# Attention products of probabilities and values issued in two pieces of two heads

## The diff under test

A step's products of probabilities and values are issued in two pieces: heads 0 and 1 ("P") behind the first pair of score and maximum, heads 2 and 3 ("X") behind the third. The waits stand before the first piece, and the count of finished steps rises behind the second.

```diff
-            if (len(scores) == 2 or not scores) and 0 <= p - LAG < NE and ("X", (p - LAG,)) not in items:
+            if len(scores) == 3 and 0 <= p - LAG < NE and ("P", (p - LAG,)) not in items:
+                items.append(("P", (p - LAG,)))
+            if (len(scores) == 1 or not scores) and 0 <= p - LAG < NE and ("X", (p - LAG,)) not in items:
+                if ("P", (p - LAG,)) not in items:
+                    items.append(("P", (p - LAG,)))
                 items.append(("X", (p - LAG,)))
         if not items and 0 <= p - LAG < NE:
-            items.append(("X", (p - LAG,)))
+            items += [("P", (p - LAG,)), ("X", (p - LAG,))]
...
-            def values(k):
+            def values(k, heads):
...
+                if heads[0] == 0:
+                    if b % SUP == 0:
+                        pe.wait_ge(vg_ready, g * NS + b // SUP + 1)
+                    if b >= SUP * s:
+                        pe.wait_ge(masked, sum(1 for _, t, c in STEPS[:k + 1] if c >= SUP * t))
+                    if b == 0:
+                        pe.wait_ge(po_read, BLOCKS.index((g, s)) + 1)
+                    pe.wait_ge(exp_done, (k + 1) * G)
-                for h in range(G):
+                for h in heads:
                     last = pe.matmul(po[h * R:(h + 1) * R, off:W], vg[:, b, h, :],
                                      probs[k % NPS][:, h, off:W], start=(b == 0), stop=(b == SUP * (s + 1) - 1))
-                last.then_inc(pv_done, 1)
+                if heads[-1] == G - 1:
+                    last.then_inc(pv_done, 1)
...
+                    if kind == "P":
+                        values(args[0], (0, 1))
                     if kind == "X":
-                        values(args[0])
+                        values(args[0], (2, 3))
```

## What the kernel has to compute

```python
q, k, v = (qkv[0], qkv[1], qkv[2])                 # 16 heads, 8 features each
scores = jnp.einsum('bhqd,bhkd->bhqk', q, k) / math.sqrt(hd)
scores = jnp.where(causal[None, None], -jnp.inf, scores)
attn = jax.nn.softmax(scores, axis=-1)
attn_out = jnp.einsum('bhqk,bhkd->bhqd', attn, v)
```

## Where the time went without the edit

| | us |
|---|---|
| median of 3 runs (lowest, highest) | 698.33 (697.86, 701.57) |
| the profiled execution | 696.5 |
| its span in the trace | 694.5 |
| TensorE busy | 573.4 |
| VectorE busy | 521.5 |
| ScalarE busy | 440.3 |
| GpSimd busy | 295.6 |

### Its profile

One profiled execution on the slowest core, in us unless ns is written; L12 is line 12 of the kernel. 1 busy time (PEld: TensorE's weight loads), 2 busy tenths in 40 slices (PEclk: granted clock), 3 DMA queues, 4 the chain that ended last, 5 costly groups with the idle time before them and its releaser, 6 DMA issues.

```text
span 694.5 us, 13874 instructions
## 1 busy us (share of the span) xinstructions
PE 573.4 (83%) x4518; PEld 281.6 (41%) x4518; DVE 521.5 (75%) x1154; ACT 440.3 (63%) x915; POOL 295.6 (43%) x558
## 2 busy tenths in 40 slices
PE   4679888989999999999999999998696139998870
PEld 2333232333332433322432323332464128998770
DVE  4889889889889889799789799430487875766564
ACT  3433666688788898798898789887331105554432
POOL 5751245251479242421211220202576716777760
PEclk9965999999999999999999999999999558999995
DMA  5000000000000000000000000000422301111216
GB/s 127 0 1 0 1 1 1 1 3 1 1 2 1 1 3 1 1 1 2 2 1 1 1 2 1 1 1 0 123 67 63 92 8 47 46 47 49 49 35 181
DMA packets 24084, 16.87 MB, mean 24 GB/s; under 512 B 5855, under 2 KB 22722, under 8 KB 24016
## 3 DMA queue, kind: packets, MB, share of 16 engines
q1 hardware_dynamic: 18912, 10.02, 5.3%
q0 software_dynamic: 2560, 4.73, 2.7%
q10 hardware_dynamic: 2544, 1.25, 0.7%
HBM read 11.79 MB, written 4.72 MB: 24 GB/s over the span
## 4 chain that ended last, share of the span: by engine, by line
PE 60%; DVE 16%; ACT 11%; issue 7%; DMA 3%; POOL 2%; DVEq 0%; ACTq 0%; POOLq 0%
PE ps L1167 17%; PE ps L1236 13%; ACT probs L794 8%; DVE mpart L956 8%; PE ps L1340 6%; PE ps L1207 4%; PE ps L1220 3%; PE ps L1223 2%; PE ps L1359 2%; PE ps L1270 2%; PE ps L1350 2%; DMA xg<-xn_rows,source 2%; PE ps L1152 1%; PE ps L1263 1%; PE ps L1203 1%
## 5 line engine op out<-in xcount | busy, mean ns | idle before, releaser
L956 DVE TENSOR_REDUCE mpart<-ps 128x1 f32<-128x512 f32 (+3 forms) x640 | 343.9, 603 | 47.7 <-PE ps L1225 28.7
L794 ACT ACTIVATE probs<-ps 128x512 f32<-128x512 f32 (+3 forms) x640 | 295.7, 545 | 65.4 <-PE ps L1236 64.4
L1236 PE MATMUL ps<-qmT,kz 64*128 64x512 bf16 (+3 forms) x640 | 179.6, 355 | 19.3 <-ACT probs L794 11.2
L1167 PE MATMUL ps<-probs,vg 128*32 128x512 f32 (+3 forms) x1280 | 151.5, 546 | 2.8 <-POOL probs L651 1.5
L1220 PE MATMUL ps<-kz,qT 64*128 64x512 bf16 x384 | 132.6, 396 | 5.0 <-DVE mpart L956 3.8
L651 POOL TENSOR_SCALAR_AFFINE_SELECT probs<-probs 128x512 f32<-128x512 f32 x64 | 40.8, 637 | 178.9 <-ACT probs L794 178.9
L1236 PEld LDWEIGHTS ps<-qmT,kz 64*128 64x128 bf16 x640 | 43.7, 94 | 179.8 <-ACT probs L794 144.8
L1223 PE MATMUL ps<-kz,qT 64*128 64x384 bf16 (+3 forms) x256 | 67.2, 320 | 3.8 <-DVE mpart L956 2.1
L1340 PE MATMUL ps<-wall_gu,xh 128*128 x160 | 50.5, 359 | 6.5 <-issue 5.9
L707 POOL DMA_INDIRECT xg<-xn_rows,source x40 | 41.0, 1026 | 30.2 <-DVE source L1083 18.2
L1224 PE MATMUL ps<-maskb,identb 64*128 64x128 bf16 x256 | 52.4, 227 | 0.0
(11 more groups left out here) (187 smaller groups left out, 868.7 us busy)
## 6 DMA issues: line engine op xcount, KB each, us to landing
wgu<-in_L_ffn_Wg SPq DMA_DIRECT2D x9, 176.0 KB, 2.4
wgu<-in_L_ffn_Wu SPq DMA_DIRECT2D x9, 176.0 KB, 2.5
wdn<-in_L_ffn_Wd SPq DMA_DIRECT2D x9, 128.0 KB, 2.5
x_in<-in_L_attn_x SPq DMA_DIRECT2D x4, 256.0 KB, 4.6
xn_rows<-xn SPq DMA_DIRECT2D x4, 256.0 KB, 3.3
x_in<-y_rows SPq DMA_DIRECT2D x4, 256.0 KB, 5.4
yk<-y_rows ACTq DMA_DIRECT2D x4, 256.0 KB, 6.1
out<-attn SPq DMA_DIRECT2D x4, 256.0 KB, 2.5
```

Of the source, the lines that this page charges most:

```text
L794: act.activation(probs[k % NPS][:, h, off:W], sT[(n["S"] - 1) % NB][:, 0:W - off], ACT.Exp, scale=SCALE).then_inc(exp_done, 1)
L956: v.tensor_reduce(out=mpart[j % 2][:, i, h, c:c + 1], in_=spot((kind, args))[:, 0:reading], axis=AX, op=ALU.max).then_inc(mx_free, 1)
L1167: last = pe.matmul(po[h * R:(h + 1) * R, off:W], vg[:, b, h, :], probs[k % NPS][:, h, off:W], start=(b == 0), stop=(b == SUP * (s + 1) - 1))
L1236: pe.matmul(sT[(n["S"] - 1) % NB][:, 0:W - off], kz[rows_of(h), g % 2, h // 2, b * P:(b + 1) * P], queries("R", (g, s))[rows_of(h), h // 2 ...
```

## Forecast, written ahead of the run

TensorE's order of work per attention step was taken as the bound: 140 us for a second copy of the products plus 16 for entries less 66 of slack, net 90, gave 788 us, range 745 to 830.

## On the chip

The kernel now needs 13.8% more time.

| | before | after |
|---|---|---|
| median, us (lowest, highest) | 699.78 (697.86, 701.57), 4 runs | 795.45 (793.83, 796.81), 4 runs |
| the profiled execution, us | 696.5 | 796.1 |
| its span, us | 694.5 | 794.1 |

The kernel became slower: 1.1379 times the time of before, 95% interval 1.1354 to 1.1404, some 96 us. The page of the kernel after: busy time of the engines, the chain that ended last (by engine and by line), and the groups on the path (busy us, mean ns of one, idle time before and what ended it).

What follows compares the result with a forecast made beforehand.

Steps and rivals of the forecast that it cites:

- a block of four heads runs in two waves: TensorE's probability-value products: four heads side by side, first pass then second; two heads alone need as long, half the array idle.
- A second copy of the products' time: On TensorE, the step pays the block's time twice; less some 0.07 us overlap, this adds about 140 us.
- 160 more entries: Entering a block from the pair ahead costs 0.32 us against 0.22 between pairs; 0.1 us each, 16 us in all.
- Slack absorbs 66 us: The step's last pair starts 0.41 us late, waiting for ScalarE; over 160 steps 66 us of added work is absorbed.
- The sum of 90 us: Net time added to the kernel: 140 for the copy plus 16 for entries less 66 of slack, giving 788 us.
- A step that grows from about 2.4 to about 3.0 us: Attention step lengthens this much while the nearest engines keep their work per step, so they have room.
- The strongest way to the other side: Half blocks take half the time; only 16 us of entries, within slack; about 682 us; faster by over 0.5% given 0.06.

## Review

### Why the prediction came out

The kernel took 795.45 us; 788 had been forecast, within 745 to 830. The main cause of the loss is that half of TensorE's array is left unused. The four heads' products go to four separate sets of 32 output rows and run side by side; a piece of two heads uses two of the four parts and lasts as long as the whole block, 1.05 us against 1.06, and a step has two of them. The products' busy time rose from 151.5 to 295.0 us on the engine that set the pace. With the two pieces cut by columns instead of by heads, in the same places and with the same waits, the kernel took 697.93 us against 701.60 before (ratio 0.9956, 95% interval 0.9921 to 0.9991).

- **That a block of four heads runs in two waves, four heads wide, and two heads need the same two waves: confirmed.** It had been read from eight instructions that end after 1.06 us though four start within the first 0.05. A piece of two heads starts two at once and two more later; in a kernel with four pieces of one head, a piece starts its two instructions one behind the other. One, two and four heads took 1.05, 1.05 and 1.06 us in the rows read. The Trainium skill, page TensorE: Matmul & The Clock Gate, section Measured speedup vs the span model, says that packed tiles take one matmul's time plus some 4 ns for each further tile; the trace agrees in size, with 0.01 to 0.02 us between one head and four.
- **A second copy of the products' time, about 140 us: confirmed in size.** Their busy time grew by 143.5 us. Some 0.07 us at the end of each piece lies under the next pair of score and maximum, 11 us for 160 more pieces, so 132 us were added to TensorE's order where 140 had been forecast.
- **160 more entries, from a score into a piece, at 0.1 us, 16 us: borne out by the trace, not isolated by a run.** In a full step after the change a piece starts 0.31 us behind the score ahead of it, where a score follows a score by 0.23: 0.08 us, 13 us for 160 entries. The Trainium skill, page TensorEngine Tiling (Array Packing), section Key Properties, says that changing the tiling mode drains the engine; the trace doesn't settle this, as the 0.08 us fits with it, but the score ahead is recorded until 0.07 us after the piece has started (387.01 + 0.38 against 387.32 us). The kernel with pieces cut by columns makes these entries too, and its time did not rise, so they and its 35 us more of busy products fit into the slack.
- **Slack absorbs 66 us: this is the term that was mis-sized.** It had been taken from one step, in which the last score started 0.41 us late behind ScalarE, times 160 steps. That step does not stand for all: from the first product of values to the last TensorE had been idle for 32.8 us, and in its whole trace only 11.2 us of idle time, 41 times, are put down to scores that waited for ScalarE. From before to after the products of values grew by 143.5 us and that stretch by 97: idle time of TensorE fell by 15.5 us, and the time in which only other products ran by 31, so more than half of what was absorbed is that the other products ran closer together. What was absorbed in the terms of the forecast is an estimate, the rest that the sum leaves: 132 + 13 - 96 = 49 us, 0.31 us a step.
- **The sum of 90 us against 96 measured: in part luck.** The slack was 17 us too large, the copy 8 and the entries 3, and these errors cancel but for 6 us.
- **A step that grows from about 2.4 to about 3.0 us, with room on the nearest engines: confirmed.** A full step with nothing else in it takes 3.04 us, and the mean over the stretch went from 2.61 to 3.22 us (418 and 515 us for 160 steps). ScalarE's exponentials wait for scores 133.9 us in place of 64.4.
- **The strongest way to the other side, that the four instructions that start together are both passes of two heads, so that a piece takes half the time (682 us): refuted.** A piece of two heads lasts 1.05 us, and one head's two instructions do not start together.

The new places by themselves matter little. With the whole block of four heads moved behind the first pair of score and maximum, where the first piece stands, the kernel took 705.65 us (ratio 1.0072, interval 1.0025 to 1.0120), and behind the third pair 700.89 us (0.9989, 0.9948 to 1.0029). Once TensorE had little slack left, the price came through in full: going from pieces of two heads to pieces of one added 287.7 us of products and 289 us of time, to 1084.8 us in a single run.

### What to carry to other kernels

Products that ran side by side on parts of the array behaved here as one unit of issue: a piece that held only some of them lasted as long as all. To make such a block finer, cut it along the columns that stream through the array (here the 512 queries) and keep every part of the array filled; in this kernel that was the difference between 795 and 698 us. To see which it is, count how many of a block's instructions start together in the timeline and compare the group's mean length times its count with its busy time: 1280 x 546 ns is 699 us of instructions in 151.5 us, 4.6 at a time in the mean, and after the change 695 in 295.0, 2.4 at a time. And size slack over the whole stretch: one step gave 66 us where about 49 were absorbed.

### What was not expected of the hardware

Four column-wise parts, each with float32 products of 128 rows, cost almost nothing beside one: 1.06 us for eight instructions against 1.05 us for two. Halving the columns does not quite halve a block, 0.64 us against 1.06, so cutting by columns too has a price: 186.3 us busy against 151.5. Here it lay in the slack: TensorE's idle time in the stretch fell from 32.8 to 17.2 us, other products lay 19.2 us tighter, and the stretch kept its 418 us.
